# Scores from float32r 12-bit parts in one pass, and one strip maximum over two ring banks

**Profiler page.** How to read it: one execution, slowest core, us unless ns; L and a number is a source line. 1 busy time by engine, 2 the same in 40 slices (tenths; PEclk the granted TensorE clock), 3 DMA queues, 4 the chain that set the end, 5 groups by cost and what they waited for, 6 DMA issues and landing times.

```text
span 314.2 us, 9063 instructions; the slowest of 8 cores (305.6 to 314.2 us)
## 1 busy us (share of the span) xinstructions
PE 277.5 (88%) x3438; PEld 143.6 (46%) x3438; DVE 225.9 (72%) x608; ACT 193.0 (61%) x394; POOL 54.2 (17%) x117
## 2 busy tenths in 40 slices
PE   7797398689597999997999999999999999999973
PEld 5464164336344454443444544354444444554542
DVE  0363633868447899998999999999999994242233
ACT  1556017445327777775767776877777778777720
POOL 0018104600155431000000010000003000222122
PEclk9799569959979999999999999999999999999998
DMA  5988959716995394871000000000001000000010
GB/s 139 233 237 156 320 133 189 174 58 172 204 170 143 107 253 129 183 155 19 3 3 4 2 3 2 1 4 2 3 4 33 5 2 3 2 19 33 20 35 33
DMA packets 31626, 26.64 MB, mean 85 GB/s; under 512 B 3040, under 2 KB 30176, under 8 KB 31584
## 3 DMA queue, kind: packets, MB, share of 16 engines
q1 hardware_dynamic: 31584, 26.06, 34.5%
HBM read 18.62 MB, written 7.34 MB: 83 GB/s over the span
## 4 chain that ended last, share of the span: by engine, by line
PE 49%; SPq 14%; DMA 13%; DVE 10%; issue 6%; ACT 5%; POOL 1%; POOLq 0%; ACTq 0%; DVEq 0%
PE p_score L760 15%; PE p_out L787 14%; PE p_ring L735 7%; SPq L630 6%; DMA k_parts<-parts 6%; DVE strip_max L1019 5%; PE p_ring L796 4%; DMA x<-in_x 3%; PE p_ring L706 2%; SPq L650 2%; DMA q_stack<-q_parts 2%; PE p_ring L716 2%; DVE unused L1027 2%; PE p_ring L836 1%; ACT probs L911 1%
## 5 line engine op out<-in xcount | busy, mean ns | idle before, releaser
L911 ACT ACTIVATE probs<-p_score 128x512 f32<-128x512 f32 (+1 forms) x288 | 150.5, 571 | 57.0 <-PE p_score L760 37.4
L1019 DVE TENSOR_REDUCE strip_max<-p_ring 128x1 f32<-128x512 f32 x192 | 118.4, 683 | 8.0 <-PE p_ring L735 7.3
L760 PE MATMUL p_score<-q_stack,k_stack 64*128 64x256 bf16 (+3 forms) x1280 | 88.0, 257 | 3.1 <-DMA q_stack<-max_t 1.4
L787 PE MATMUL p_out<-probs,v_ext 128*17 128x256 f32 (+3 forms) x1280 | 85.1, 355 | 0.2 <-ACT probs L911 0.2
L1027 DVE CUSTOM_DVE_ANT_0 unused<-p_ring,late_strip 128x256 bf16<-128x256 f32 (+1 forms) x128 | 64.3, 553 | 23.0 <-PE p_ring L735 22.5
L735 PE MATMUL p_ring<-k_stack,q_stack 64*128 64x512 bf16 (+1 forms) x320 | 59.6, 370 | 12.7 <-DMA q_stack<-q_parts 4.1
L760 PEld LDWEIGHTS p_score<-q_stack,k_stack 64*128 64x128 bf16 x1280 | 48.1, 95 | 40.0 <-ACT probs L911 29.5
L735 PEld LDWEIGHTS p_ring<-k_stack,q_stack 64*128 64x128 bf16 x320 | 16.8, 93 | 48.3 <-issue 15.2
L787 PEld LDWEIGHTS p_out<-probs,v_ext 128*17 128x17 f32 x1280 | 24.5, 96 | 31.3 <-issue 15.1
L558 POOL CAST max_parts<-neg_max 128x8 bf16<-128x8 f32 x12 | 2.3, 189 | 122.7 <-DVE neg_max L1038 122.7
L766 PE MATMUL p_score<-ident,late_keys 64*128 64x64 bf16 x256 | 21.2, 193 | 0.0
(11 more groups left out here) (71 smaller groups left out, 209.6 us busy)
## 6 DMA issues: line engine op xcount, KB each, us to landing
k_stack<-k_parts SPq DMA_DIRECT2D x32, 192.0 KB, 5.2
k_parts<-parts SPq DMA_DIRECT2D x8, 512.0 KB, 5.9
q_stack<-q_parts SPq DMA_DIRECT2D x32, 96.0 KB, 4.6
x_keys_t<-in_x_t SPq DMA_DIRECT2D x4, 512.0 KB, 6.2
k_stack<-in_k_fixed SPq DMA_DIRECT2D x8, 256.0 KB, 6.9
q_parts<-parts SPq DMA_DIRECT2D x8, 256.0 KB, 5.8
x_queries_t<-in_xq_t SPq DMA_DIRECT2D x4, 256.0 KB, 7.2
q_stack<-in_q_fixed SPq DMA_DIRECT2D x8, 128.0 KB, 7.0
```

Source lines behind the costliest of these rows:

```text
L760: last[e] = pe.matmul(banks[e][:, at:at + cols], k_stack[half_rows(e), half, jj, i * P:(i + 1) * P], q_stack[half_rows(e), half, c, jj, q0 ...
L787: mm = pe.matmul(p_out[j * OUT_ROWS:j * OUT_ROWS + VALUE_COLS, q0:q0 + cols], v_ext[:, i, g * HG + j], probs[n % PROB_SLOTS][:, at:at + co ...
L911: act.activation(probs[n % PROB_SLOTS][:, first:first + cols], p_score[m % SCORE_SLOTS][:, 0:cols], ACT.Exp).then_inc(exp_done, 1)
L1019: dve.tensor_reduce(dst, p_ring[:, SLOT[item]], AX.X, ALU.max).then_inc(strips_free, 1)
```

**Old kernel.**

| | us |
|---|---|
| median of 3 runs | 316.72 |
| range | 315.46 to 324.23 |
| the profiled execution, its own time | 316.01 |
| span of its slowest core (core 2) | 314.2 |
| spans of all cores | 305.6 to 314.2 |
| busy in the span: TensorE, VectorE, ScalarE, GpSimd | 277.5, 225.9, 193.0, 54.2 |
| mean granted TensorE clock, core 2 | 0.952 |

**Reference program.**

```python
def attn(x, W_attn, b_attn, W_proj, b_proj, temperature):   # x (4, 2048, 256), 16 heads of 16
    q, k, v = jnp.split(x @ W_attn + b_attn, 3, axis=-1)
    att = jnp.einsum('bqhd,bkhd->bhqk', q, k) / math.sqrt(16) / temperature
    att = att + slopes[:, None, None] * (pos[None, :] - pos[:, None])   # ALiBi, causal: else -inf
    y = jnp.einsum('bhqk,bkhd->bqhd', softmax(att), v).reshape(B, T, C)
    return y @ W_proj + b_proj
x = layernorm(x + attn(x))
w = clip(round(W / mean|W|), -1, 1) * mean|W|
out = layernorm(x + x @ w.T)
```

**Change tried.** Queries and keys are split into two float32 parts by a bit mask (12 significant bits in the high part, the rest in the low one) in place of three bfloat16 parts; three pairs of parts, 48 rows, with 8 ALiBi rows and 2 rows for the maximum fit one half of the array, so each piece of scores is one float32r matmul. The strips are float32r too. VectorE makes all high parts (a bitwise AND), then GpSimd or VectorE the low part by one subtraction. ScalarE evacuates a projection once. The fixed rows are kept small in HBM and broadcast over the heads by the load, after a copy from HBM to HBM at the start. Off the diagonal the two strips of a pair are reduced by one instruction, unless the second strip lies in bank 0 of the ring. The planner's durations and weights are new too, so the order of the work changes.

```diff
-PARTS = 3
...
-Q_MAIN, K_MAIN = (0, 0, 1), (1, 0, 0)
-Q_REST, K_REST = (0, 1, 2), (2, 1, 0)
-assert set(zip(Q_MAIN + Q_REST, K_MAIN + K_REST)) == {(i, j) for i in range(3) for j in range(3) if i + j <= 2}
-FIXED_ROWS = HALF - PARTS * D
-
-Q_STORED, Q_MAIN_AT, Q_REST_AT = (0, 0, 1, 2), 0, 1
-K_STORED, K_MAIN_AT, K_REST_AT = (2, 1, 0, 0), 1, 0
-for stored, main, main_at, rest, rest_at in ((Q_STORED, Q_MAIN, Q_MAIN_AT, Q_REST, Q_REST_AT), (K_STORED, K_MAIN, K_MAIN_AT, K_REST, K_REST_AT)):
-    assert stored[main_at:main_at + PARTS] == main and stored[rest_at:rest_at + PARTS] == rest
-STORED = len(Q_STORED)
-MAX_ROWS = PARTS
-ALIBI_PARTS = FIXED_ROWS // NCH
+PARTS = 2
+K_PARTS, Q_PARTS = (0, 1, 0), (0, 0, 1)
+assert set(zip(Q_PARTS, K_PARTS)) == {(i, j) for i in range(PARTS) for j in range(PARTS) if i + j < PARTS}
+K_RUNS, Q_RUNS = ((0, 2), (2, 1)), ((0, 1), (1, 2))
+for runs, wanted in ((K_RUNS, K_PARTS), (Q_RUNS, Q_PARTS)):
+    assert sorted((at + i, i) for at, n in runs for i in range(n)) == list(enumerate(wanted))
+PRODUCT_ROWS = len(K_PARTS) * D
+ALIBI_ROWS, MAX_ROWS = PARTS * NCH, PARTS
+FIXED_ROWS = ALIBI_ROWS + MAX_ROWS
+STRIP_ROWS, SCORE_ROWS = PRODUCT_ROWS + ALIBI_ROWS, PRODUCT_ROWS + FIXED_ROWS
+assert SCORE_ROWS <= HALF
+HIGH_BITS = 0xFFFFF000
...
+def in_pairs(p):
+
+    u, t, s, j = STRIP_PAIRS[p]
+    return s < UNITS[u][0]
+
+
+def reduced_by(p, e):
+
+    return "reduce", p, 1 if in_pairs(p) else e
...
+def high_part(values):
+
+    return (values.view(np.uint32) & np.uint32(HIGH_BITS)).view(np.float32)
...
-    rest = (slopes[None, :, None] * (np.arange(T, dtype=np.float32)[None, None, :] - centre[:, None, None])).astype(np.float32)
-    alibi = []
-    for _ in range(ALIBI_PARTS):
-        alibi.append(rest.astype(bf16))
-        rest = rest - alibi[-1].astype(np.float32)
-    alibi = np.concatenate(alibi).reshape(-1, H // 2, 2, T).transpose(2, 0, 1, 3)
-
-    k_fixed = np.zeros((2, 2 * FIXED_ROWS, H // 2, T), bf16)
-    q_fixed = np.zeros((2, 2 * FIXED_ROWS, NCH, H // 2, CW), bf16)
-    for e in range(2):
-        first = fixed_row(e) - fixed_row(0)
-        k_fixed[MAIN_HALF, first:first + FIXED_ROWS] = alibi[e]
-        k_fixed[REST_HALF, first:first + MAX_ROWS] = 1.0
-        for c in range(NCH):
-            q_fixed[MAIN_HALF, first + c:first + FIXED_ROWS:NCH, c] = 1.0
+    k_fixed = np.ones((FIXED_ROWS, T), np.float32)
+    k_fixed[:ALIBI_ROWS] = np.repeat(np.arange(T, dtype=np.float32)[None, :] - centre[:, None], PARTS, axis=0)
+    q_fixed = np.zeros((2, (2 * NCH - 1) * PARTS, H // 2, CW), np.float32)
+    high = high_part(slopes)
+    for s, part in enumerate((high, slopes - high)):
+        q_fixed[:, (NCH - 1) * PARTS + s] = part.reshape(H // 2, 2).T[:, :, None]
...
-    scr_q = nc.dram_tensor("q_parts", (KC, STORED, D, H // KC // 2, 2, TQ), BF16, kind="Internal").ap()
-    scr_k = nc.dram_tensor("k_parts", (KC, STORED, D, H // KC // 2, 2, T), BF16, kind="Internal").ap()
+    scr_q = nc.dram_tensor("q_parts", (KC, PARTS, D, H // KC // 2, 2, TQ), F32, kind="Internal").ap()
+    scr_k = nc.dram_tensor("k_parts", (KC, PARTS, D, H // KC // 2, 2, T), F32, kind="Internal").ap()
+    scr_fixed = {name: nc.dram_tensor(f"{name}_kept", io[name].shape, F32, kind="Internal").ap() for name in ("k_fixed", "q_fixed")}
...
-        rest = {e: m.sb(f"rest_{e}", [P, CH]) for e in ("dve", "pool")}
-        parts = m.sb("parts", [P, BUFFERS, STORED, CH], BF16)
-
-        k_stack = m.sb("k_stack", [P, 2, H // 2, T], BF16)
-        q_stack = m.sb("q_stack", [P, 2, NCH, H // 2, CW], BF16)
+        parts = m.sb("parts", [P, BUFFERS, PARTS, CH])
+
+        k_stack = m.sb("k_stack", [P, H // 2, T], F32R)
+        q_stack = m.sb("q_stack", [P, NCH, H // 2, CW], F32R)
...
-        p_max = [p_ring[0:PARTS * HG * QT, slot, 0:P // 2].bitcast(BF16) for slot in range(RING)]
+        p_max = [p_ring[0:PARTS * HG * QT, slot, 0:P] for slot in range(RING)]
...
-        def split_parts(eng, key, name):
+        def high_parts(eng, name):
 
             w = split_place(name)
-            u, mine = w % BUFFERS, [y for y in SPLITS if split_engine(y) == key]
-            nth = mine.index(name)
-            steps = 3 * nth
-            stored = Q_STORED if name[0] == "q" else K_STORED
-            part = [parts[:, u, stored.index(s)] for s in range(PARTS)]
+            u = w % BUFFERS
             eng.wait_ge(ring_free[SLOT[name]], FREE[name])
-            if nth:
-                eng.wait_ge(split_step[key], steps)
-            eng.tensor_tensor(rest[key][:], full[:, w % FULL_BUFFERS], part[0], ALU.subtract).then_inc(split_step[key], 1)
-            eng.wait_ge(split_step[key], steps + 1)
-            eng.tensor_copy(part[1], rest[key][:]).then_inc(split_step[key], 1)
-            eng.wait_ge(split_step[key], steps + 2)
-            eng.tensor_tensor(part[2], rest[key][:], part[1], ALU.subtract).then_inc(split_step[key], 1)
-            eng.wait_ge(split_step[key], steps + 3)
-            eng.sem_inc(split_done[u], 1)
-
-        def split_maximum(eng, u):
-
-            step = lambda k: MAX_STEPS * u + k
+            if w >= BUFFERS:
+                eng.wait_ge(parts_stored[u], 16 * stores_up_to(w - BUFFERS))
+            eng.tensor_scalar(parts[:, u, 0].bitcast(U32), full[:, w % FULL_BUFFERS].bitcast(U32), HIGH_BITS, None, ALU.bitwise_and).then_inc(high_done, 1)
+
+        def low_parts(eng, name):
+
+            w = split_place(name)
+            u = w % BUFFERS
+            eng.wait_ge(high_done, HIGHS.index(name) + 1)
+            eng.tensor_tensor(parts[:, u, 1], full[:, w % FULL_BUFFERS], parts[:, u, 0], ALU.subtract).then_inc(split_done[u], 1)
+
+        def low_maximum(eng, u):
+
             if u:
                 eng.wait_ge(ring_ready, READY["turn", u - 1])
-            eng.wait_ge(max_step, step(1))
-            eng.tensor_copy(max_parts[:, :, 0], neg_max[:]).then_inc(max_step, 1)
-            eng.wait_ge(max_step, step(2))
-            eng.tensor_tensor(max_rest[:], neg_max[:], max_parts[:, :, 0], ALU.subtract).then_inc(max_step, 1)
-            eng.wait_ge(max_step, step(3))
-            eng.tensor_copy(max_parts[:, :, 1], max_rest[:]).then_inc(max_step, 1)
-            eng.wait_ge(max_step, step(4))
-            eng.tensor_tensor(max_parts[:, :, 2], max_rest[:], max_parts[:, :, 1], ALU.subtract).then_inc(max_step, 1)
+            eng.wait_ge(max_step, MAX_STEPS * u + 2)
+            eng.tensor_tensor(max_parts[:, :, 1], neg_max[:], max_parts[:, :, 0], ALU.subtract).then_inc(max_step, 1)
...
-                    rows = slice(HALF - FIXED_ROWS, HALF + FIXED_ROWS)
-                    for half in (MAIN_HALF, REST_HALF):
-                        sp.dma_start(k_stack[rows, half, :, keys], io["k_fixed"][half, :, :, keys]).then_inc(load_in[name], 16)
-                        sp.dma_start(q_stack[rows, half, c], io["q_fixed"][half, :, c]).then_inc(load_in[name], 16)
+                    if c == 0:
+                        sp.wait_ge(load_in["constants"], loaded["constants"])
+                    window = slice((NCH - 1 - c) * PARTS, (NCH - 1 - c) * PARTS + ALIBI_ROWS)
+                    for e in range(2):
+                        rows = slice(HALF * e + PRODUCT_ROWS, HALF * e + SCORE_ROWS)
+                        src = scr_fixed["k_fixed"][:, keys].unsqueeze(1).broadcast_to([FIXED_ROWS, H // 2, CH])
+                        sp.dma_start(k_stack[rows, :, keys].bitcast(F32), src).then_inc(load_in[name], 16)
+                        rows = slice(HALF * e + PRODUCT_ROWS, HALF * e + STRIP_ROWS)
+                        sp.dma_start(q_stack[rows, c].bitcast(F32), scr_fixed["q_fixed"][e, window]).then_inc(load_in[name], 16)
+                elif name == "constants":
+                    for kept in scr_fixed:
+                        sp.dma_start(scr_fixed[kept], io[kept]).then_inc(load_in[name], 16)
...
-            def load_stack(split, stack, src, main_at, rest_at, sem):
+            def load_stack(split, stack, src, runs, sem):
 
                 w = split_place(split)
                 sp.wait_ge(parts_stored[w % BUFFERS], 16 * stores_up_to(w))
                 for e in range(2):
                     rows = src[:, :, :, e].rearrange("s d h t -> (s d) h t")
-                    row = product_row(e)
-                    for half, at in ((MAIN_HALF, main_at), (REST_HALF, rest_at)):
-                        sp.dma_start(stack[row:row + PARTS * D, half], rows[at * D:(at + PARTS) * D]).then_inc(sem, 16)
+                    for at, n in runs:
+                        sp.dma_start(stack[HALF * e + at * D:HALF * e + (at + n) * D].bitcast(F32), rows[0:n * D]).then_inc(sem, 16)
...
-                    mm = pe.matmul(banks[e][:, 0:width], q_stack[half_rows(e), MAIN_HALF, c, jj, t * P:(t + 1) * P],
-                                   k_stack[half_rows(e), MAIN_HALF, jj, s * CH:s * CH + width], start=True, stop=True)
+                    mm = pe.matmul(banks[e][:, 0:width], q_stack[half_rows(e, STRIP_ROWS), c, jj, t * P:(t + 1) * P],
```

(86 more changed lines are left out.)

48 lines of the change are left out of this document (24 added, 24 removed).

**Forecast.** The prediction took VectorE and TensorE as nearly full from 100 to 260 us, only TensorE near its limit afterwards, and neither full before. It summed 316.7 - 10 - 15 - 9 = 283 us, 80% between 268 and 302.

**After the run.** New time over old: 1.056, so slower.

The changed kernel takes 332.74 us (median of 4 runs, 331.04 to 333.85), against 316.09 us before beside it: ratio 1.056, 95% interval 1.046 to 1.065. It is 5.6% slower. Every time given is the median of all runs of a kernel, while ratios and intervals compare only runs in which neither group of four cores ran at a lowered clock, so a ratio can differ a little from the quotient of two medians.

A forecast was written before the change was run, and what follows sets the result against it.

The forecast's parts named there:

- The sum: Whole kernel: 316.7 us less savings of 10, 15 and 9 us gives 283 us.
- a float32r pass costing what a bfloat16 one does: TensorE's scores: condition, with two 64-row halves still running together, for about 40 of 88.0 us to go.
- the right rival: Strips and scores: float32r weights load like float32 at 216 ns, time near 340 us; all outcomes over 2% slower 0.11.
- The merged reductions: VectorE, off-diagonal strips: each merged pair saves about 155 ns; 72 pairs give 11 us, 10 of it before 260 us.
- Halved score matmuls: TensorE: about 40 of 88.0 us of scores go, shortening the time after 260 us by 15 us.
- The first half of the step: From 100 to 260 us, halving score matmuls at first brings no more than VectorE allows.
- the middle: From 100 to 260 us: VectorE busy 155.3 and TensorE 155.5 of 160 us, both nearly full.
- The early part: Before 100 us: fewer evacuations and split passes, longer packets, smaller fixed rows, against 12 new masks, save 9 us.
- the last stretch: After 260 us: less TensorE backlog and quicker last scores save 15 us, until ScalarE's exponentials limit.

**Why the prediction was wrong.**

I had forecast 283 us (268 to 302), faster with a chance of 0.84; the kernel takes 332.74 us, 5.6% more than before.

**The main cause: float32r matmuls cost more than bfloat16 ones.** The sum rested on a float32r pass costing what a bfloat16 one does, so that some 40 of the 88.0 us of scores would go. It is this step that turned the sign. With the changed kernel's order, DMA loads and stores as they are, but strips and scores reading only the upper halves of the same words as bfloat16, the time is 313.2 us instead of 332.7: 19.5 us for the operand type alone, more than the loss of 16.6. The row that fits it is the weight load: 199 to 202 ns against 95 or 96. There are two effects. The score matmuls became half as many, but each takes 323 ns where it took 257, so their busy time fell by 8.5 us and not by 40. And the strips, which were a single pass before too, gained nothing from the change and paid: 59.6 to 75.5 us, of which the bfloat16 reads give back 12.7 (62.8). The bfloat16 masks between the scores went from 21.2 to 25.8 us, and with bfloat16 reads to 17.9. TensorE's busy time rose by 16.6 us. With the strips alone as bfloat16 the kernel takes 325.2 us, so strips are about 7.5 of the 19.5 us; the other 12 are put down to the scores by difference, as scores alone were not tried.

The prediction named the right rival (weights that load as slowly as float32 ones, 216 ns) and gave the direction of its time, but it took about 340 us for it and only 0.11 as the chance of all slower outcomes. The measured 199 ns is nearly that load. The price was too high because it set 960 loads laid end to end (207 us) against a busy time of 144 us in which loads overlap: the 960 loads are busy 90.8 us (57.6 for scores, 33.2 for strips), as two loads of a pair take 0.19 to 0.20 us together in the timeline.

**Where the 19.5 us arise.** Compared are the slowest cores of the changed kernel and of the one with bfloat16 reads, 332.1 and 311.0 us, 21.1 apart. At 100 us the changed kernel has issued 54 strip matmuls, the one with bfloat16 reads 66: six pairs behind, about 8 us at the later pace of 1.31 us a pair (127 pairs from 100 us to the last strip at 266.1). Its last strip starts 18.4 us later, so about 10 us more arise in between, and 2.7 us in the tail. A part of the first 8 us is TensorE's clock. The windows of the changed kernel, with the granted clock in the third column from the end:

```profile
70.00:75.00 5.00, 1.33 (x27) 0.75 (x21) 0.47 (x3) 1.29 (x4) 0.00 (x0) 0.78 1.01 120
75.00:80.00 5.00, 4.28 (x38) 2.89 (x37) 3.01 (x6) 2.00 (x4) 2.49 (x2) 0.50 1.05 284
80.00:85.00 5.00, 5.00 (x46) 3.26 (x42) 3.38 (x14) 0.83 (x3) 0.00 (x0) 0.50 1.05 228
85.00:90.00 5.00, 5.00 (x44) 2.65 (x44) 1.85 (x5) 2.56 (x5) 0.00 (x0) 0.50 0.82 255
90.00:95.00 5.00, 5.00 (x44) 3.15 (x41) 4.42 (x14) 1.03 (x3) 0.20 (x1) 0.50 0.20 32
95.00:100.00 5.00, 4.16 (x18) 2.80 (x17) 1.93 (x7) 1.93 (x7) 0.00 (x0) 0.83 0.02 5
```

TensorE idled for 3.3 us before 74.7 us, the clock fell to half (1.2 GHz), and stayed there to about 97 us, although TensorE was busy 19.3 of the 20 us from 75 to 95. With bfloat16 reads, in the same order and after a gap of 2.9 us before 71.9, it was back at full from 80 us on:

```profile
75.00:80.00 5.00, 5.00 (x54) 2.39 (x50) 3.76 (x16) 1.74 (x4) 1.72 (x2) 0.51 1.07 254
80.00:85.00 5.00, 4.45 (x77) 2.10 (x74) 4.41 (x14) 3.48 (x8) 0.00 (x0) 1.00 1.00 279
```

Summed over windows of 4 us as twice the missing share, the eight cores spend 48 to 65 us at the half clock in the changed kernel, 27 to 51 with bfloat16 reads and 17 to 27 before. That the type of the operands changes this is shown by the pair of runs; by what mechanism is not. The cores, which have work of the same size, allow an estimate of its share. On average they spend 56 us at the half clock in the changed kernel and 39 with bfloat16 reads, and their spans are 327.0 and 306.7 us. Two cores with the same time at the half clock, 51.2 us in the changed kernel (span 322.4) and 51.3 with bfloat16 reads (311.0), still differ by 11.4 us. So, as an estimate from one profiled execution of each, a little over half of the difference is the longer matmuls at equal clock, and the rest goes with the clock. The Trainium skill, in TensorE: Matmul & The Clock Gate, section What's actually happening, describes the two rates and that the gate goes by how busy the array is; the fall after an idle stretch agrees, and how long the clock then stayed low is told by the windows above.

**The merged reductions: 10 us forecast, nothing measured.** The step was: 155 ns of each reduction are overhead, and a merged pair saves one. The overhead came from the means of single instructions (686 ns for 512 columns, 421 for 256), and each of those contains time in which the next instruction already runs. Eight reductions in a row take 4.88 us, 610 ns each; four merged ones 4.62 us. With the merge alone the kernel before takes 318.4 us beside 315.8 (ratio 1.006), and its reductions are busy 114.5 us instead of 118.4, 48 ns a pair. In the changed kernel, putting two reductions back for every pair leaves the time at 332.4 us. The Trainium skill, in Vector Engine (DVE) Microarchitecture Reference, section 5.2 Measured stream behaviour on trn2, gives 1.0417 ns a column and about 75 ns an instruction after overlap in the queue; by that, an estimate, 512 columns are 608 ns, and the trace's 610 agrees.

**Halved score matmuls: 15 us forecast, 4 measured even in bfloat16.** With one bfloat16 pass in the kernel before, which leaves the low parts and the row maximum out of the product and keeps all else, the time is 312.2 us beside 316.3. From 150 to 200 us TensorE is then busy 44.8 of 50 us and VectorE 49.7. The first half of the step was right in what it forecast: the middle brings next to nothing (0.7 us up to the last strip), and the gain comes at the end. The 15 us were too large for two reasons. Strips, on which every score waits, end no earlier: the last one starts at 258.7 us instead of 259.4. And after it there are only 216 score matmuls left in the kernel before, busy 15.1 us; half of them are busy 9.9, so the end had some 5 us of TensorE time to give, and it became 3.2 us shorter (54.8 to 51.6).

**The early part: 9 us forecast, a later start measured.** The sum took fewer passes and longer packets as a gain. The first strip matmul starts at 40.4 us instead of 33.3, and the store of a projection's parts lands after 10.0 us instead of 5.9, with the same bytes; with bfloat16 reads it is 10.2 us, so the operand type has no part in it. Yet all that is new besides merge and operand type adds up to nothing clear of noise: one bfloat16 pass with the merge in the old order takes 312.3 us (ratio 0.990), the new order with bfloat16 reads 313.2 (0.994). In the new order the last strip starts 7.6 us later (266.1 against 258.5 us), and what follows it is shorter by 6.8 (44.9 against 51.7). In the changed kernel, too, the end after the last strip is shorter than before, 47.6 us against 54.8, while that strip starts 25.1 us later. What makes the stores slower (the form of the transfers, the new copies from HBM to HBM, or what runs beside them) was not tried and stays open.

**What held.** That VectorE and TensorE are both nearly full in the middle of the kernel before, and that the last stretch depends on scores, were right readings; they limit the gain, and the forecast added the savings as if each stood alone. That VectorE by itself limits the middle is not shown: with the merge alone its busy time falls by 5.1 us (225.9 to 220.8) and the time does not.

**What to carry to other kernels.**

Halving the number of matmuls buys little if each new one is dearer (here 8.5 of 88.0 us); price weight load and stream of the new type apart, from a trace that has it, and list the matmuls that were one pass already, for they only pay. Take an instruction's overhead from a run of instructions back to back in the timeline and not from the mean of single ones, which counts the overlap with the next as cost. And where two engines are both full, a saving on one is worth what the other leaves of it: here 4 us came of a 29 us cut in TensorE's score time (88.0 to 58.7 us busy with a single bfloat16 pass).

**What the runs showed of the hardware that I had not expected.**

- A float32r weight load of 58 x 128 takes 199 ns on average, a bfloat16 one of the same shape 96. The surcharge of a score matmul is 38 ns at 256 columns and 83 ns at 64, that of a strip 65 ns at 512 columns and 64 at 256.
- bfloat16 matmuls between float32r ones get dearer too: the 256 masks are 25.8 us busy among float32r scores, 17.9 among bfloat16 ones. The reverse holds as well: the float32r scores are 79.5 us busy beside float32r strips and 86.6 beside bfloat16 ones.
- Reading every second bfloat16 of a strided view costs a load nothing that the trace shows: 96 ns against 95 for packed ones. The strips of 512 columns take 410 ns there and 382 in the kernel before; whether the stride of the moving operand or the new order is the reason was not tried.
- After the same kind of gap (3.3 and 2.9 us) TensorE once stayed at 1.2 GHz for some 20 us of nearly gapless work with float32r operands, for about 10 us with bfloat16 ones in the same order.
